# Forming the pseudoinverse's norms, diagonal blocks and transposes between the last residual heads

## The chip, the cores and the metric

The kernel runs on all 8 cores of one Trainium2 chip, as one program launched once. Each core has its own TensorE (PE; PEld is its weight load), VectorE (DVE), ScalarE (ACT), GpSimd (POOL) and SyncE (SP), each with its own queue of instructions, tied together by semaphores. The metric is the device time of the slowest core in microseconds (us), median of the runs; lower is better.

## The reference, cut to what matters

The input is 32 images of 128 channels by 48 x 48 = 2304 tokens. A dynamic convolution block is added to it (group norm, then a 3 x 3 convolution whose weights come from each image), and then a Nystrom attention with 8 heads of 16, 64 landmarks and a residual convolution of 33 taps along the tokens:

```
q_land, k_land = means of q, k over 36 tokens each            # 64 landmarks
attn1, attn2, attn3 = softmax(q k_land^T), softmax(q_land k_land^T), softmax(q_land k^T)
abs_x = |attn2|;  col = abs_x.sum(-1);  row = abs_x.sum(-2)
z = attn2^T / (max(col) * max(row))                            # maxima over ALL images and heads
for 6 times:  xz = x z;  z = 0.25 z (13 I - xz (15 I - xz (7 I - xz)))
out = attn1 z (attn3 v) + residual_conv(v);  out = out W_out + b_out
```

The two maxima run over the attention matrices of all 32 images. Each core therefore computes the convolution block and the 64 x 64 landmark attention of all 32 images, and the rest only for its own 4.

## The kernel before

The program has three phases, each a block in which every engine has its own written-out order of instructions; a barrier of all engines stands between two phases.

**Convolution phase** (`phase_conv`). 32 images stream through; of each the landmark attention is kept for the last 8 (tile `XALL`, two heads stacked on the 128 partitions, four pairs side by side), its exponential sums `SM`, their reciprocals `RC`, and column maxima `RM` (one column per four images). At the end of the phase `last_rounds` holds, for every engine, a hand-written order in which the first own image's projections (k, v, q), the landmark maxima and the residual convolution are mixed with the last images' statistics. Its end is this: TensorE runs `column_sums(7)` (L887), heads 0 to 3 of the residual convolution (`residual`, two accumulated matmuls per head, L927 and L928), `landmark_shift` (four transposes of one column, L936), heads 4 to 7. Each fp32 matmul is two passes in the trace. ScalarE copies each head out (`residual_out`, L694) and the shift rows (L703) in the same order. VectorE ends with `column_max(7)` (L479) and `landmark_maxima` (L498). These matmuls go round through PSUM banks 0 to 5; banks 6 and 7 hold the statistics and landmark scores of the streaming images.

**Pseudoinverse phase** (`phase_pinv`). Its entry, before the change: VectorE forms `cs` = `SM` x `RC` (L1123), and the maxima `rm` and `cm` along the free axis, copies the own images' matrices from `XALL` into block-diagonal tiles `XD[j]` (L1130, two halves for each of 4 slots j; the rest of `XD` was zeroed early in the convolution phase, as was that of `BD`), and fills a part of `Q` (`start_p`, L1121). TensorE turns `cm` and `rm` into rows (L1271, L1272), transposes the four pairs of each `XD[j]` into PSUM bank 2j+1 (`turn`, L1253), and ScalarE copies each result into `XT[j]` (`turned`, L1195), which lay on the tiles `U`. VectorE takes the two maxima from PSUM (L1135, L1136), multiplies them and takes the reciprocal (L1140); TensorE spreads it over all partitions (L1277), VectorE copies it to `INV` (L1142). TensorE's order is: maxima, four `turn`, the spreading matmul, then `first_a(j)`, the first product of each slot (`XT` by `XT`, L1247; every product of the phase has this line). ScalarE scales each by `INV` (L1206) into `AD`, VectorE copies the diagonal blocks into `Q` (`start_a`, L1149), and the 24 ticks of the iteration follow (6 iterations by 4 slots).

**Attention phase** (`phase_attention`). The four own images one after another; out goes an image at a time.

The part of TensorE's order at the end of the convolution phase that matters:

```
column_sums(B // 4 - 1)
for h in range(NH // 2):
    residual(h)
landmark_shift()
for h in range(NH // 2, NH):
    residual(h)
```

Of the kernel before, what the change touches and what calls it, by code (L numbers as in the profile page):

```python
# [7 lines left out]
ALU = mybir.AluOpType  # L8
ACT = mybir.ActivationFunctionType
AX = mybir.AxisListType  # L10
# [3 lines left out]
B, C, HH, WW = 32, 128, 48, 48  # L14
# [5 lines left out]
NH, DH = 8, 16  # L20
LM = 64
SEG = N // LM
PAIRS = NH // 2
# [114 lines left out]
def phase_conv(nc, g):  # L138
# [8 lines left out]
    with ExitStack() as ph:  # L147
# [75 lines left out]

        PAIR = (B - 2, B - 1)
        gsegp = t_("gsegp", [C, 2])
        kbdp = hx[:, 0:2 * NH * LM].rearrange("p (i h j) -> p i h j", i=2, h=NH)
        free1, free2 = sum1[:].rearrange("p m s -> p (m s)"), sum2[:].rearrange("p m s -> p (m s)")
        exp_ = [free1[:, PAIRS * LM * i:PAIRS * LM * (i + 1)].rearrange("p (a j) -> p a j", a=PAIRS) for i in range(2)]
# [163 lines left out]
        def _(dve):  # L392
# [95 lines left out]
            def landmark_max(c, pairs=range(PAIRS)):  # L488

                for p in pairs:  # L490
                    bank, before = USE["m3", c * PAIRS + p]
                    dve.wait_ge(d_ready[bank], before + 1)
                    v.tensor_reduce(pm3[:, p, c:c + 1], PS[:, bank, 0:CW], axis=AX.X, op=ALU.max).then_inc(d_free[bank], 1)

            def landmark_maxima():
# [41 lines left out]
            def last_rounds():  # L537

                t = B - 1
                residual(t, 0)  # L540
                residual(t, 1)
                values_out(0)
                residual(t, 2)
                residual(t, 3)
                column_max(t // 4 - 1)
                statistics(t)
                last_sums(t)
                landmark_sums(t - 1)
# [12 lines left out]
                softmax_factor_pair(0)  # L561
                landmark_max(1)
                softmax_factor(t - 2)
                landmark_max(2)
                softmax_factor_pair(1)
                values_out(5)
                landmark_max(3)
                landmark_max(4)
                landmark_max(5)
                column_max(B // 4 - 1)  # L570
                landmark_maxima()

            def one(t):

# [34 lines left out]
        def _(act):  # L609
# [86 lines left out]
            def landmark_shift():  # L696

                for j in range(2):
# [4 lines left out]
                        last = a.copy(land_shift[row:row + 1, :], PS[0:1, bank, 128 * p:128 * (p + 1)])  # L703
                    last.then_inc(d_free[bank], 1)

            def landmarks_pair_out():

                act.wait_ge(e_land, 1)
                a.copy(qkp, pS[:, 0:4 * LM].rearrange("p (t i j) -> p t i j", t=2, i=2)).then_inc(e_qk, 1)
# [9 lines left out]
            def last_rounds():  # L719
# [28 lines left out]
                for h in range(NH // 2):  # L748
                    residual_out(h)
                landmark_shift()  # L750
                for h in range(NH // 2, NH):
                    residual_out(h)

            def one(t):

# [29 lines left out]
        def _(pe):  # L785
# [158 lines left out]
            mm(PS[0:CM, F_BANK, 0:WW], K[:, K_ON:K_ON + CM], neg[:], start=True, stop=True)  # L944
            mm(PS[128 - CM:128, F_BANK, 512 - WW:512], K[:, K_ON:K_ON + CM], neg[:], start=True, stop=True)

            def group_stats_pair():

                pe.wait_ge(x1_mean, B)
# [21 lines left out]
            def last_rounds():  # L971
# [38 lines left out]
                for h in range(NH // 2):  # L1010
                    residual(h)
                landmark_shift()
                for h in range(NH // 2, NH):
                    residual(h)

            def one(t):

# [34 lines left out]
def phase_pinv(nc, g):  # L1052
# [8 lines left out]
    with ExitStack() as ph:  # L1061
# [3 lines left out]
        AD = [t(f"AD{j}", square) for j in range(SLOTS)]  # L1065
        Q, CQ, U, V = ([t(f"{n}_{j}", stacked) for j in range(SLOTS)] for n in ("Q", "CQ", "U", "V"))
        W = V
        XT = [tile[:].rearrange("p a t j -> p a (t j)") for tile in U]
        cs = t("cs", [128, B, PAIRS])
        cm, rm, row = t("cm", [128, 1]), t("rm", [128, 1]), t("row", [1, 4])  # L1070

        m_cols, m_rows, m_inv, m_bc, m_ready = (
            s(n) for n in ("m_cols", "m_rows", "m_inv", "m_bc", "m_ready"))
        (x_here, x_turned, xt_here, a0_ps, a0_taken, a_here, q_here, p_here, c_ps, c_here, b_here, u_here, v_here, w_here, q_ps, z_ps) = (
            s("p_" + n) for n in ("x_here", "x_turned", "xt_here", "a0_ps", "a0_taken", "a_here", "q_here", "p_here", "c_ps", "c_here", "b_here",
                                  "u_here", "v_here", "w_here", "q_ps", "z_ps"))
        pool_gate = s("p_pool_gate")
        halves = [slice(0, LM), slice(LM, 2 * LM)]
# [1 line left out]
        def bank(n):  # L1080

            return PS[:, n, :].rearrange("p (a j) -> p a j", a=PAIRS)
# [33 lines left out]
        def _(dve):  # L1116
# [6 lines left out]
            v.tensor_tensor(cs[:], SM[:], RC[:], ALU.mult)  # L1123
            v.tensor_reduce(rm[:], RM[:], axis=AX.X, op=ALU.max).then_inc(m_cols, 1)
            v.drain()
            v.tensor_reduce(cm[:], cs[:].rearrange("p b a -> p (b a)"), axis=AX.X, op=ALU.max).then_inc(m_cols, 1)

            for j in range(SLOTS):
                for h in halves:
                    last = v.tensor_copy(XD[j][h, :, h], XALL[h, MINE + j:MINE + j + 1, :].rearrange("p b (a j) -> p (b a) j", a=PAIRS))  # L1130
                last.then_inc(x_here, 1)
            for j in range(SLOTS):
                start_p(j)
            dve.wait_ge(m_rows, 1)
            v.tensor_reduce(row[:, 0:1], PS[0:1, 0, 0:128], axis=AX.X, op=ALU.max)  # L1135
            v.tensor_reduce(row[:, 1:2], PS[0:1, 0, 128:256], axis=AX.X, op=ALU.max)  # L1136
            v.drain()
            v.tensor_tensor(row[:, 2:3], row[:, 0:1], row[:, 1:2], ALU.mult)
            v.drain()
            v.reciprocal(row[:, 3:4], row[:, 2:3]).then_inc(m_inv, 1)  # L1140
            dve.wait_ge(m_bc, 1)
            v.tensor_copy(INV[:], PS[:, 0, 256:257]).then_inc(m_ready, 1)  # L1142
            v.drain()

            def start_a(j):

# [42 lines left out]
        def _(act):  # L1189
            a = nc.scalar  # L1190

            def turned(j):

                act.wait_ge(x_turned, j + 1)
                a.copy(XT[j], bank(2 * j + 1)).then_inc(xt_here, 1)  # L1195

            def diagonal(dst, src):

                for h in halves:
# [24 lines left out]


            for j in range(SLOTS):
                turned(j)
            act.wait_ge(m_ready, 1)
            for j in range(SLOTS):
                first_a(j)  # L1230
            step_c(0)
            step_c(1)
# [8 lines left out]
        def _(pe):  # L1241
# [8 lines left out]
            def turn(j):  # L1250

                for p in range(PAIRS):
                    last = nc.tensor.transpose(PS[:, 2 * j + 1, 2 * LM * p:2 * LM * (p + 1)], XD[j][:, p, :], ident)  # L1253
                last.then_inc(x_turned, 1)

            def first_a(j):

                pe.wait_ge(xt_here, j + 1)
                heads(2 * j + 1, XT[j], XT[j]).then_inc(a0_ps, 1)

            def step_c(n):
# [8 lines left out]
            pe.wait_ge(m_cols, 2)  # L1270
            nc.tensor.transpose(PS[0:1, 0, 0:128], cm[:], ident)  # L1271
            nc.tensor.transpose(PS[0:1, 0, 128:256], rm[:], ident).then_inc(m_rows, 1)  # L1272
            for j in range(SLOTS):
                pe.wait_ge(x_here, j + 1)
                turn(j)
            pe.wait_ge(m_inv, 1)
            mm(PS[:, 0, 256:257], K[0:1, K_ON:K_ON + 128], row[:, 3:4], start=True, stop=True).then_inc(m_bc, 1)  # L1277

            def step_q(n):

# [756 lines left out]
```

## Time and profile before

| | |
|---|---|
| time, median of 3 runs | 706.33 us (706.16 to 723.34) |
| profiled execution: its own time, its span | 705.82 us, 704.0 us (core 4, the slowest) |
| spans of the eight cores | 699.2 to 704.0 us |
| busy PE, DVE, ACT, POOL | 89%, 76%, 76%, 52% of the span |
| convolution phase; pseudoinverse; attention (core 4) | to 372.7; 373.0 to 441.1; 441.3 to 704.0 us |
| first product of the pseudoinverse on TensorE | starts at 378.56 us |

The span is the time from the slowest core's first to its last instruction. Instructions are shown with start, duration, engine, source line, operation, output and input tiles; "idle before" is how long the engine had nothing to do and what released it. Several like instructions in a row are merged into one row, with their count. A matmul's end is modelled, and its row reaches past the start of the next one; the weight loads (PEld) give the pace. PEclk is the granted TensorE clock of a stretch as a share of 2.4 GHz.

### The profile page before, as it was taken

What the parts mean: (1) busy time and instruction counts of PE and PEld (TensorE: products, weight loads), DVE (VectorE), ACT (ScalarE), POOL (GpSimd) and SP (SyncE); (2) the same over time, 40 slices, a digit from 0 to 9 for tenths busy, and PEclk for the clock granted to TensorE, in tenths of its full rate; (3) what the DMA queues carried; (4) which work ended last, traced back from release to release, by engine and by line L of the source; (5) the groups of instructions that cost most, each with busy time, mean ns of one, the idle gap of its engine ahead of it and who ended that gap; (6) DMA issues with size and microseconds to landing.
All of it is one profiled execution on the core that took longest, in us unless ns stands there. A gap on an engine that the chain in (4) does not pass through costs nothing. (4 is left out here: it accounts for less than half of the span.)

```text
span 704.0 us, 18279 instructions; the slowest of 8 cores (699.2 to 704.0 us)
## 1 busy us (share of the span) xinstructions
PE 624.2 (89%) x7020; PEld 356.9 (51%) x7052; DVE 535.4 (76%) x1141; ACT 532.0 (76%) x1189; POOL 364.1 (52%) x341
## 2 busy tenths in 40 slices
PE   0899899889999999999697998799989998999896
PEld 0444444444444444445456888554554455445532
DVE  2598888888889888886566999568656865685568
ACT  3589999999999999998574987756575657565643
POOL 2389888988889888896632542032203220322002
PEclk9999999999999999999899999999999999999999
DMA  8433323362233322300000000000010001001001
GB/s 254 154 137 135 130 86 125 137 193 95 111 137 135 134 92 114 136 1 2 1 1 0 1 2 1 3 1 2 17 54 1 1 27 45 2 1 42 28 3 68
DMA packets 8086, 45.96 MB, mean 65 GB/s; under 512 B 704, under 2 KB 3008, under 8 KB 3520
## 3 DMA queue, kind: packets, MB, share of 16 engines
q1 hardware_dynamic: 8000, 44.79, 18.1%
q8 instruction: 57, 0.93, 0.6%
q14 instruction: 29, 0.24, 0.1%
HBM read 40.07 MB, written 4.72 MB: 64 GB/s over the span
## 5 line engine op out<-in xcount | busy, mean ns | idle before, releaser
L825 PE MATMUL PS<-c_FP,c_Wd 128*64 128x288 f32 x768 | 108.1, 416 | 0.7 <-ACT c_FP L645 0.7
L399 DVE SCALAR_TENSOR_TENSOR X<-PS,c_bias_o,XV 128x576 f32<-128x576 f32 x128 | 98.2, 802 | 2.1 <-PE PS L794 2.1
L271 POOL TENSOR_TENSOR c_hx<-XV 128x1152 f32<-128x1152 f32 x32 | 86.4, 2700 | 2.3 <-DVE c_wcs L438 2.0
L431 DVE TENSOR_REDUCE c_raw<-XV 128x3 f32<-128x768 f32 x96 | 86.9, 930 | 0.0
L1505 DVE TENSOR_REDUCE M<-PS 128x8 bf16<-128x512 f32 x72 | 46.4, 686 | 47.6 <-remote 44.8
L812 PE MATMUL PS<-XV,c_wcs 128*32 128x384 f32 (+1 forms) x768 | 78.3, 498 | 1.1 <-ACT c_FP L645 0.2
L278 POOL TENSOR_TENSOR c_sum<-X 128x1152 f32<-128x1152 f32 x31 | 71.0, 2290 | 4.9 <-issue 4.6
L618 ACT ACTIVATE junk<-XV 128x2304 bf16<-128x2304 f32 x32 | 68.8, 2151 | 3.2 <-DMA XV<-in_x 1.9
L825 PEld LDWEIGHTS PS<-c_FP,c_Wd 128*64 128x64 f32 x768 | 52.0, 137 | 35.3 <-ACT c_FP L645 3.4
L645 ACT ACTIVATE c_FP<-PS,c_fb 128x384 f32<-128x384 f32 x96 | 53.8, 607 | 17.4 <-PE PS L812 17.3
L1457 POOL TENSOR_TENSOR X<-X,Z 128x384 f32<-128x384 f32 x23 | 23.0, 1001 | 82.9 <-ACT Z L1670 82.9
L630 ACT ACTIVATE junk<-X 128x2304 bf16<-128x2304 f32 x31 | 65.5, 2114 | 0.0
L1540 DVE RECIPROCAL rec<-PS 128x384 f32<-128x384 f32 x23 | 58.7, 2554 | 8.7 <-PE PS L1835 8.7
L1630 ACT ACTIVATE E<-PS 128x768 f32<-128x768 f32 x48 | 38.9, 823 | 34.2 <-PE PS L1809 34.2
L794 PE MATMUL PS<-c_Y,c_T 32*128 32x288 f32 x512 | 55.5, 447 | 0.0
L284 POOL TENSOR_TENSOR c_sum<-c_sum 128x576 f32<-128x576 f32 x31 | 40.7, 1312 | 25.5 <-DVE c_xl L443 24.8
L1622 ACT ACTIVATE E<-PS 128x1024 f32<-128x1024 f32 x36 | 36.9, 1025 | 14.9 <-PE PS L1743 14.8
L1330 POOL COPY VH<-XV 32x408 f32<-32x408 f32 (+1 forms) x24 | 11.9, 495 | 64.8 <-ACT XV L1652 63.3
L1111 POOL TENSOR_SCALAR V<-Q 128x512 f32<-128x512 f32 x24 | 20.1, 837 | 44.7 <-DVE Q L1172 22.7
L623 ACT ACTIVATE c_junkm<-c_hx 128x1152 bf16<-128x1152 f32 x32 | 38.8, 1212 | 0.7 <-POOL c_hx L271 0.7
L671 ACT ACTIVATE c_ex<-PS,c_nmx 128x64 f32<-128x64 f32 x120 | 35.9, 313 | 1.3 <-DVE c_nmx L469 1.1
L794 PEld LDWEIGHTS PS<-c_Y,c_T 32*128 32x128 f32 x512 | 26.4, 183 | 19.3 <-issue 19.2
(232 smaller groups left out, 1489.4 us busy)
## 6 DMA issues: line engine op xcount, KB each, us to landing
XV<-in_x SPq DMA_DIRECT2D x32, 1152.0 KB, 5.9
out<-X SPq DMA_DIRECT2D x3, 1152.0 KB, 4.3
out<-X SPq DMA_DIRECT2D x1, 768.0 KB, 3.2
c_T<-in_tables SPq DMA_DIRECT2D x1, 609.5 KB, 10.5
TM<-in_skew SPq DMA_DIRECT2D x1, 512.0 KB, 8.8
TNP<-in_skew SPq DMA_DIRECT2D x1, 384.0 KB, 11.0
out<-X SPq DMA_DIRECT2D x2, 192.0 KB, 1.9
K<-in_consts SPq DMA_DIRECT2D x1, 377.0 KB, 8.1
```

The lines of the kernel that those rows point to most:

```text
L271: p.tensor_tensor(hx[:], X[:, u % XRING, 0:N // 2], X[:, u % XRING, N // 2:N], ALU.add).then_inc(x_half, 1)
L278: p.tensor_tensor(sum1[:], seg[:, :, 0:SEG // 2], seg[:, :, SEG // 2:SEG], ALU.add)
L399: v.scalar_tensor_tensor(out_rows(X1[:, b % MINE, :], half, par), PS[:, O_BANK + par:O_BANK + par + 3:2, 0:YCOLS].rearrange("p h (i w) -> ...
L431: v.tensor_reduce(raw2[:, n % 2, KK * k:KK * (k + 1)], part, axis=AX.XY, op=ALU.max)
L618: a.activation(junk[:, int(u == 1)], src, ACT.Square, scale=N ** -0.5, accum_out=st[:, u % 2, 2:3])
L630: a.activation(sink, src, ACT.Square, scale=N ** -0.5, accum_out=st[:, b % 2, 3:4]).then_inc(x1_squared, 1)
L645: a.activation(FP[:, per * c:per * (c + 1), 1:WW + 1], PS[:, f_bank(c), F_COLS[c]].rearrange("p (i w) -> p i w", w=WW), ACT.Relu, bias=fb[ ...
L794: last = mm(PS[:, O_BANK + q, 0:YCOLS], wfz[rows, q, :], Y[rows, b % 2, YCOLS * half:YCOLS * (half + 1)], start=True, stop=True)
L812: last = mm(dst[:, WW * (first - per * c):WW * (last_ - per * c)], wcs[:, m % 2, :], rows[:, r0:r0 + 2 * (last_ - first) - 1:2, :], start= ...
L825: last = mm(PS[64 * h:64 * (h + 1), Y_BANK + half, Y_COLS], Wd[:, m % 2, 64 * dx:64 * (dx + 1)], FP[:, i0:i0 + 2 * per - 1:2, dx:dx + WW], ...
L1505: v.tensor_reduce(bass.AP(groups.tensor, groups.offset, [list(groups.ap[0]), [ROWS, PAIRS], [1, 2]]), PS[:, AUX[bank], :].rearrange("p (g ...
L1540: v.reciprocal(rec[:], PS[:, DEN_BANK, 0:CW]).then_inc(den_free, 1)
```

## The change

The entry of the pseudoinverse phase is moved into `last_rounds` of the convolution phase. On VectorE `norm_maxima`, four `diagonal_blocks(j)` and `norm_inverse` follow `landmark_maxima`. On TensorE `turn_maxima` follows `landmark_shift`, `turn_blocks(j)` stands before each of heads 4 to 7, and `spread_inverse` stands behind head 7. On ScalarE `turned(j)` stands before each copy of heads 4 to 7. The maxima and the spread value use PSUM bank 7, and all four blocks bank 6, each block waiting for ScalarE's copy of the one before. `XT` lies on the tiles `BD` in place of `U`. In the pseudoinverse phase `first_a` waits for nothing but the barrier, and ScalarE's scaling no longer waits for `INV`; `start_p` stays there. Arithmetic and instruction counts are the same.

```diff
@@ phase_conv @@
+        cs, cm, rm, row = t_("cs", [128, B, PAIRS]), t_("cm", [128, 1]), t_("rm", [128, 1]), t_("row", [1, 4])
+        INV, XD = g["INV"], g["XD"]
+        XT = g["BD"]
...
@@ phase_conv, vector @@
+            def norm_maxima():
+                v.tensor_tensor(cs[:], SM[:], RC[:], ALU.mult)
+                v.tensor_reduce(rm[:], RM[:], axis=AX.X, op=ALU.max).then_inc(m_cols, 1)
+                v.drain()
+                v.tensor_reduce(cm[:], cs[:].rearrange("p b a -> p (b a)"), axis=AX.X, op=ALU.max).then_inc(m_cols, 1)
+            def diagonal_blocks(j):
+                if j == 0:
+                    dve.wait_ge(l_xs, B - 2)
+                if MINE - j <= 2:
+                    dve.wait_ge(e_xs[j - (MINE - 2)], 1)
+                for h in (slice(0, LM), slice(LM, 2 * LM)):
+                    last = v.tensor_copy(XD[j][h, :, h], XALL[h, MINE + j:MINE + j + 1, :].rearrange("p b (a j) -> p (b a) j", a=PAIRS))
+                last.then_inc(x_here, 1)
+            def norm_inverse():
+                dve.wait_ge(m_rows, 1)
...
+                v.reciprocal(row[:, 3:4], row[:, 2:3]).then_inc(m_inv, 1)
+                dve.wait_ge(m_bc, 1)
+                v.tensor_copy(INV[:], PS[:, 7, 256:257])
...
                 landmark_maxima()
+                norm_maxima()
+                for j in range(MINE):
+                    diagonal_blocks(j)
+                norm_inverse()
@@ phase_conv, scalar @@
+            def turned(j):
+                act.wait_ge(x_turned, j + 1)
+                a.copy(XT[j][:].rearrange("p a j -> p (a j)"), PS[:, 6, :]).then_inc(xt_here, 1)
...
                 landmark_shift()
-                for h in range(NH // 2, NH):
-                    residual_out(h)
+                for j in range(MINE):
+                    turned(j)
+                    residual_out(NH // 2 + j)
@@ phase_conv, tensor @@
+            def turn_maxima():
+                pe.wait_ge(m_cols, 2)
+                nc.tensor.transpose(PS[0:1, 7, 0:128], cm[:], g["ident"])
+                nc.tensor.transpose(PS[0:1, 7, 128:256], rm[:], g["ident"]).then_inc(m_rows, 1)
+            def turn_blocks(j):
+                pe.wait_ge(x_here, j + 1)
+                if j:
+                    pe.wait_ge(xt_here, j)
+                for p in range(PAIRS):
+                    last = nc.tensor.transpose(PS[:, 6, 2 * LM * p:2 * LM * (p + 1)], XD[j][:, p, :], g["ident"])
+                last.then_inc(x_turned, 1)
+            def spread_inverse():
+                pe.wait_ge(m_inv, 1)
+                mm(PS[:, 7, 256:257], K[0:1, K_ON:K_ON + 128], row[:, 3:4], start=True, stop=True).then_inc(m_bc, 1)
...
                 landmark_shift()
-                for h in range(NH // 2, NH):
-                    residual(h)
+                turn_maxima()
+                for j in range(MINE):
+                    turn_blocks(j)
+                    residual(NH // 2 + j)
+                spread_inverse()
@@ phase_pinv: the same steps removed on all three engines; what waits changes in these places @@
-        XT = [tile[:].rearrange("p a t j -> p a (t j)") for tile in U]
+        XT = BD
...
-                turned(j)
-            act.wait_ge(m_ready, 1)
-            for j in range(SLOTS):
                 first_a(j)
...
-                pe.wait_ge(xt_here, j + 1)
                 heads(2 * j + 1, XT[j], XT[j]).then_inc(a0_ps, 1)
```

## Rows read from the trace of the kernel before

**Rows 1.** The page, busy us by engine, share of the span, instructions.

```profile
PE 624.2 (89%) x7020; PEld 356.9 (51%) x7052; DVE 535.4 (76%) x1141; ACT 532.0 (76%) x1189; POOL 364.1 (52%) x341
```

**Rows 2.** Busy time by stretch, core 4: stretch, length, five engines (instructions), PEclk, DMA, GB/s.

```profile
362.90:372.70 9.80, 9.35 (x45) 6.37 (x44) 1.45 (x5) 4.97 (x14) 0.00 (x0) 1.00 0.01 2
372.70:378.56 5.86, 3.20 (x20) 2.05 (x20) 4.45 (x19) 2.35 (x4) 0.00 (x0) 1.00 0.01 1
```

**Rows 3.** Order of time, core 4, end of convolution phase: start, us, engine, line, operation [idle before].

```profile
364.27 0.18 DVE L498 TENSOR_REDUCE m<-pm 128x4 f32<-128x24 f32 x1
...
365.84 0.44 PEld L928 LDWEIGHTS PS<-VH,TNP 128*128 128x128 f32 x2
...
366.86 0.44 PEld L928 LDWEIGHTS PS<-VH,TNP 128*128 128x128 f32 x2
...
367.37 0.08 PEld L936 LDWEIGHTS PS<-K,m 128*1 128x1 f32 x1
...
367.62 0.30 PEld L936 LDWEIGHTS PS<-K,m 128*1 128x1 f32 x3 [0.17 <-issue]
...
367.95 0.30 PEld L927 LDWEIGHTS PS<-XV,TM 128*128 128x128 f32 x2
...
368.11 1.06 ACT L703 CAST land_shift<-PS 1x128 bf16<-1x128 f32 x4
...
371.58 0.67 PE L928 MATMUL PS<-VH,TNP 128*128 128x288 f32 x2
372.29 0.40 ACT L694 COPY XV<-PS 128x288 f32<-128x288 f32 x1 [0.62 <-PE PS L928]
```

**Rows 4.** Order of time, core 4, entry of the pseudoinverse phase.

```profile
372.99 0.29 DVE L1123 TENSOR_TENSOR cs<-SM,RC 128x128 f32<-128x128 f32 x1 [8.54 <-PEq L147]
...
373.65 2.44 DVE L1130 COPY XD<-XALL 64x256 f32<-64x256 f32 x8
...
373.78 0.27 PE L1271 MATMUL PS<-K,cm 128*1 128x128 f32 x1 [1.54 <-DVE cm L1126]
...
373.89 0.27 PE L1272 MATMUL PS<-K,rm 128*1 128x128 f32 x1
374.28 0.42 PEld L1253 LDWEIGHTS PS<-K,XD 128*128 128x128 f32 x4 [0.41 <-DVE XD L1130]
...
374.98 2.45 ACT L1195 COPY U<-PS 128x512 f32<-128x512 f32 x4 [2.29 <-PE PS L1253]
...
376.12 0.90 DVE L1121 COPY Q<-K 128x256 f32<-128x256 f32 x4
...
376.94 0.27 DVE L1135 TENSOR_REDUCE row<-PS 1x1 f32<-1x128 f32 x1
...
378.05 0.15 DVE L1140 RECIPROCAL row<-row 1x1 f32<-1x1 f32 x1 [0.43 <-issue]
...
378.26 0.38 PE L1277 MATMUL PS<-row,K 1*128 1x1 f32 x2 [1.46 <-DVE row L1140]
...
378.67 0.16 DVE L1142 COPY INV<-PS 128x1 f32<-128x1 f32 x1 [0.47 <-PE PS L1277]
```

**Rows 5.** Order of time, core 4, barrier between pseudoinverse and attention phase.

```profile
437.08 3.97 DVE L1156 TENSOR_SCALAR XALL<-PS,INV 64x256 f32<-64x256 f32 x8
...
441.35 0.29 PE L1740 MATMUL PS<-land_shift,ONb 1*128 1x256 bf16 x4 [1.63 <-PEq L1061]
```

**Rows 6.** Order of time, core 4: first products on TensorE (TensorE's matmuls alone), ScalarE's first scalings.

```profile
378.56 3.84 PE L1247 MATMUL PS<-U 128*128 128x128 f32 x32
...
379.82 1.52 ACT L1206 ACTIVATE AD<-PS,INV 128x512 f32<-128x512 f32 x2 [2.40 <-PE PS L1247]
```

**Rows 7.** The same on core 7: order of time of TensorE's matmuls, busy time by stretch.

```profile
375.74 5.46 PE L1247 MATMUL PS<-U 128*128 128x128 f32 x32
...
376.00:380.00 4.00, 4.00 (x24) 4.00 (x24) 1.15 (x5) 1.38 (x2) 0.62 (x1) 0.59 0.00 0
```

**Rows 8.** Busy time by stretch, core 4, a stretch before the end of the convolution phase.

```profile
340.00:345.00 5.00, 3.78 (x18) 3.06 (x16) 2.15 (x12) 2.61 (x13) 1.48 (x3) 0.67 0.01 2
```

More of the change, by code:

```diff
@@ L225, in phase_conv @@
         gsegp = t_("gsegp", [C, 2])
+        cs, cm, rm, row = t_("cs", [128, B, PAIRS]), t_("cm", [128, 1]), t_("rm", [128, 1]), t_("row", [1, 4])
+        INV, XD = g["INV"], g["XD"]
+        XT = g["BD"]
+        m_cols, m_rows, m_inv, m_bc, x_here, x_turned, xt_here = (
+            s(n) for n in ("m_cols", "m_rows", "m_inv", "m_bc", "x_here", "x_turned", "xt_here"))
         kbdp = hx[:, 0:2 * NH * LM].rearrange("p (i h j) -> p i h j", i=2, h=NH)
@@ L493, in landmark_max @@
                     v.tensor_reduce(pm3[:, p, c:c + 1], PS[:, bank, 0:CW], axis=AX.X, op=ALU.max).then_inc(d_free[bank], 1)
+            def norm_maxima():
[13 more added lines that the diff above has]
+                dve.wait_ge(m_rows, 1)
+                v.tensor_reduce(row[:, 0:1], PS[0:1, 7, 0:128], axis=AX.X, op=ALU.max)
+                v.tensor_reduce(row[:, 1:2], PS[0:1, 7, 128:256], axis=AX.X, op=ALU.max)
+                v.drain()
+                v.tensor_tensor(row[:, 2:3], row[:, 0:1], row[:, 1:2], ALU.mult)
+                v.drain()
+                v.reciprocal(row[:, 3:4], row[:, 2:3]).then_inc(m_inv, 1)
+                dve.wait_ge(m_bc, 1)
+                v.tensor_copy(INV[:], PS[:, 7, 256:257])
             def landmark_maxima():
@@ L1067, in phase_pinv @@
         W = V
-        XT = [tile[:].rearrange("p a t j -> p a (t j)") for tile in U]
[L1069 to L1075, printed above, removed]
+        XT = BD
+        (a0_ps, a0_taken, a_here, q_here, p_here, c_ps, c_here, b_here, u_here, v_here, w_here, q_ps, z_ps) = (
+            s("p_" + n) for n in ("a0_ps", "a0_taken", "a_here", "q_here", "p_here", "c_ps", "c_here", "b_here",
                                   "u_here", "v_here", "w_here", "q_ps", "z_ps"))
@@ L1121, in start_p @@
                 v.tensor_copy(Q[j][:, :, 1, :], K[:, K_SI:K_SI + LM].unsqueeze(1).to_broadcast([128, PAIRS, LM]))
[L1123 to L1126, printed above, removed]
-            for j in range(SLOTS):
-                for h in halves:
-                    last = v.tensor_copy(XD[j][h, :, h], XALL[h, MINE + j:MINE + j + 1, :].rearrange("p b (a j) -> p (b a) j", a=PAIRS))
-                last.then_inc(x_here, 1)
             for j in range(SLOTS):
                 start_p(j)
[L1134 to L1143, printed above, removed]
             def start_a(j):
@@ L1190, in _ @@
             a = nc.scalar
-            def turned(j):
-                act.wait_ge(x_turned, j + 1)
-                a.copy(XT[j], bank(2 * j + 1)).then_inc(xt_here, 1)
             def diagonal(dst, src):
@@ L1226, in _ @@
             for j in range(SLOTS):
-                turned(j)
-            act.wait_ge(m_ready, 1)
-            for j in range(SLOTS):
                 first_a(j)
@@ L1248, in heads @@
                 return last
[L1250 to L1254, printed above, removed]
             def first_a(j):
-                pe.wait_ge(xt_here, j + 1)
                 heads(2 * j + 1, XT[j], XT[j]).then_inc(a0_ps, 1)
@@ L1268, in step_c @@
                 heads(2 * j, AD[j], flat_pairs(Q[j])).then_inc(c_ps, 1)
[L1270 to L1277, printed above, removed]
             def step_q(n):
```

## The prediction

> **What bounds the kernel now.** I read the busy shares first, then the busy time by stretch around the moved steps, and last the order of time there. TensorE is busy for 89% of the span [rows 1], but what the change touches is one seam, the end of the convolution phase and the entry into the pseudoinverse phase, and there two limits follow each other. From 362.90 to 372.70 TensorE is busy for 9.35 of 9.80 us while VectorE is busy for 1.45 and ScalarE for 4.97 [rows 2]: the eight residual heads run on TensorE back to back, one every 1.02 us (the second weight load of two neighbouring heads starts at 365.84 and 366.86 [rows 3]). From 372.70 to 378.56 TensorE is busy for only 3.20 of 5.86 us, all of it transposes and a one-column matmul [rows 2]. There the reader is to see a chain in which each engine waits for another [rows 4]: the norms on VectorE at 372.99, their transposes on TensorE at 373.78, the four blocks copied, turned and copied out (to 377.43), the maxima on VectorE from 376.94, the inverse spread by TensorE at 378.26, and only then, at 378.56, the first product. So in the first stretch VectorE has nothing to do after 364.45 [rows 3], and in the second TensorE waits for it. Both stretches are wholly on the path: every later tick needs the first product.
>
> **What is removed.** ScalarE's last head copy ends at 372.29 + 0.40 = 372.69 [rows 3] and the phase's first instruction starts at 372.99 [rows 4], so the barrier between the phases costs 0.30 us. The next barrier, into the attention phase, has nearly the same price on TensorE itself: VectorE's last instruction ends at 437.08 + 3.97 = 441.05 and TensorE's first matmul starts at 441.35, again 0.30 [rows 5]. After the change the first product has nothing to wait for but that barrier, since the transposed blocks and the inverse are formed before it. From 372.69 to 378.56 are 5.87 us; less the 0.30 that stays, 5.57 us go.
>
> What follows the first product keeps its distances. ScalarE takes the first product at 379.82, 1.26 us after its start [rows 6], and no longer has to wait for the inverse. VectorE's four start copies of Q (0.90 us in all [rows 4]) now stand at the entry of the phase, under the first product and its copy: they are done 0.90 us in, and VectorE is next wanted when ScalarE's first scaling ends (1.52 us for two, 0.76 each [rows 6]), 1.26 + 0.76 = 2.02 us in. If that cover were gone they would cost their 0.90.
>
> **What is added, on TensorE between the heads.** VectorE's share costs nothing: norms and four block copies took 372.99 to 376.09 [rows 4], that is 3.1 us, and would run from 364.45 [rows 3] to about 367.6; TensorE asks for the first of them only after the shift transposes, at 367.95. It is covered by heads 1 to 3; without that cover it would cost up to the 3.1. Nothing else is queued behind it on VectorE, as the old maxima come before it. The inverse (maxima to reciprocal, 376.94 to 378.20, 1.26 us [rows 4]) would run near 368.5 to 370 under heads 4 and 5. SP and GpSimd get nothing new, and no DMA is moved.
>
> TensorE's share lengthens the bound stretch one for one:
>
> The two transposes of the maxima: they start 0.11 us apart (373.78 and 373.89 [rows 4]). The nearest whole group is the shift's own four one-column transposes with their waits, 367.37 to 367.95, 0.58 us [rows 3]. Lower bound 0.2, upper 0.6; I take 0.3, half that group.
>
> Four block groups: four weight loads in a row take 0.42 us, and the old groups followed each other every 0.61 (2.45 of ScalarE copies over four, paced by VectorE's block copies, 2.44 over four) [rows 4]. Lower bound 0.42, upper 0.61 each. The wait instructions in front of each are what I don't see; the shift group shows a gap of 0.17 us of that kind between its first and second load [rows 3]. I take 0.55, so 4 x 0.55 = 2.2 (1.7 to 2.4).
>
> The single bank: block j+1 may be turned only when ScalarE has copied out block j, and ScalarE's copy of block 0 stands behind the four shift copies that end at 368.11 + 1.06 = 369.17 [rows 3]. With a copy of at most 0.61 (a quarter of 2.45 [rows 4]) it ends at 369.78. TensorE reaches the second group at 367.95 + 0.3 + 0.55 + 1.02 = 369.82. So the head just covers it, for this block and more easily for the others (0.61 and one head copy of 0.40 in 1.57 us). With a semaphore's delay I take 0.1 in all (0 to 0.2). Here the Trainium skill speaks against the change: "Perfetto Trace Analysis", section Matmuls, wants independent groups to rotate through PSUM banks, so that the copying out of one overlaps the next. The old code used four banks, the new one uses one. By that rule the cover is lost altogether; that is the first rival below. I go by the rows, as a head stands between any two groups.
>
> The inverse's spreading matmul stands behind the last head. From its start to the end of VectorE's copy were 378.26 to 378.83, 0.57 us [rows 4]. Behind the last head it could start at 371.58 + 0.51 = 372.09 in the old times [rows 3] and end at 372.66, as ScalarE's head copy does at 372.69. I take 0.1 for a wait (0 to 0.4).
>
> Sum: 0.3 + 2.2 + 0.1 + 0.1 = 2.7 us, with bounds 1.9 and 3.6. Net 2.7 - 5.57 = -2.9 us (-3.7 to -2.0). The profiled execution took 705.82 us around its span of 704.0; it would take 702.9. The median of the runs shown is 706.33, 0.5 higher; I forecast 703.4 against it, with 702.6 to 704.3 as this case's own range.
>
> **Rivals.** First, the other side: the copy out of the single bank takes the place of the chain that was removed. If each block went its round alone, it would be 0.42 of transposes, 0.28 until ScalarE starts (374.70 to 374.98), 0.61 of copy, and ScalarE's head copy of 0.40 ahead of the next [rows 3, 4], 1.71 us each, 6.8 for four, 7.2 with the 0.3 and the 0.1 of the maxima and the spreading: 7.2 - 5.57 = +1.6, 707.9 us. It decides from 1.29 us for each block, where (5.57 - 0.4)/4 is used up. For it: the order on TensorE and ScalarE is fixed. Against it: 1.02 us of head lie in each round.
>
> Second, the clock. On this core the granted clock stayed at 1.00 (2.4 GHz) through the sparse stretch and after it [rows 2]. On core 7 it fell after the same stretch of transposes and waits, to 0.59 on average from 376 to 380, in part at 1.2 GHz, and the same 32 passes took 5.46 us where this core took 3.84 [rows 6, 7]: 1.62 us. If the new mixture of heads and transposes brings the slowest core such a fall, it pays about 1.6 of the 2.9 back: 705.0. Beside it stands the Trainium skill, "TensorE: Matmul & The Clock Gate", section "Part 4: PE-mode transpose", by which the full clock does not engage for transposes; core 7 agrees with it, and the 1.00 of this core through the same transposes [rows 2] does not. What it would do here is the same fall, at the same price. Against a fall: heads fill two thirds of that time, and the sparse stretch is gone. Core 4 itself had 0.67 from 340 to 345 [rows 8], when its work was thin.
>
> Third, a spell at 1.2 GHz that the slowest core has elsewhere falls away or is shorter, since everything later is 3 us earlier: 1.6 more gained, 701.8.
>
> Fourth, the change doesn't do what it says: the barrier's entry hides as much again, because TensorE was not ready at 373 either (its first instruction came at 373.78 [rows 4], and nothing shows that it could have been earlier), and blocks cost their upper bound: 5.57 - 0.8 - 3.6 = 1.2 gained, 705.1; with the 0.5 between median and profile this can't be told from nothing.
>
> **How the numbers follow.** Forecast 0.74, single bank 0.05, clock 0.10, spell gone 0.06, little done 0.05. The range 701.7 to 705.2 takes the forecast's bounds, the clock and the spell, and leaves the single bank and half of the little-done case out, with half of the tails. A measurement of this kernel tells 2% (14 us) from no change; the whole stretch that is removed is 5.9 us, so faster by over 2% has 0.01, slower 0.01 (a first rival together with a fallen clock all through the heads), within 2% 0.98.
>
> **What would show it.** The last head copy of the phase should end about 2.6 us later against the first head's start, the four block groups should stand between heads 4 to 7 with 0.42 of weight loads and 0.1 to 0.2 of pause each, and the first product should start 0.3 us after the barrier's last engine, with ScalarE's first scaling 1.26 us behind. Wrong would be: TensorE waiting for ScalarE's block copies by more than 0.2 us in all, VectorE's copy of the inverse ending later than the last head copy by more than 0.4, the first product more than 0.5 after the phase's first instruction, or a clock under 1.00 between the shift and the first tick.

## The result and the profile after

The changed kernel takes 702.39 us (median of 5, 701.37 to 702.75) beside 706.33 for the kernel before: ratio 0.9943, 95% interval 0.9925 to 0.996, 2.8 to 5.3 us less. Two runs of the kernel before, 723.34 and 753.83 us, fell in a slower state of the chip and are left out of the ratio. On the scale of 2% the result is no change; it is clear of noise.

To compare like with like I use one distance, called the seam: from the start of VectorE's last column maximum to the start of the first product of the pseudoinverse. In the trace of the kernel before (order of time, core 4: start, us, engine, line, operation) it begins at

```profile
363.76 0.41 DVE L479 TENSOR_REDUCE RM<-PS 128x1 f32<-128x256 f32 x1
```

and ends with the product at 378.56 [rows 6]: 14.80 us. In the changed kernel, order of time on the slowest core, now core 7:

```profile
363.18 0.41 DVE L484 TENSOR_REDUCE RM<-PS 128x1 f32<-128x256 f32 x1
...
363.78 0.28 DVE L502 TENSOR_TENSOR c_cs<-SM,RC 128x128 f32<-128x128 f32 x1
...
364.43 2.44 DVE L514 COPY XD<-XALL 64x256 f32<-64x256 f32 x8
...
367.37 0.08 PEld L994 LDWEIGHTS PS<-K,c_cm 128*1 128x1 f32 x1
...
367.54 1.06 ACT L741 CAST land_shift<-PS 1x128 bf16<-1x128 f32 x4
...
367.59 0.47 PEld L1003 LDWEIGHTS PS<-K,XD 128*128 128x128 f32 x4
...
368.02 0.30 PEld L971 LDWEIGHTS PS<-XV,TM 128*128 128x128 f32 x2
...
368.62 0.65 PE L972 MATMUL PS<-VH,TNP 128*128 128x288 f32 x2
368.62 0.59 ACT L747 COPY BD<-PS 128x512 f32<-128x512 f32 x1
...
369.32 0.42 PEld L1003 LDWEIGHTS PS<-K,XD 128*128 128x128 f32 x4 [0.51 <-issue]
369.35 0.63 PE L1003 MATMUL PS<-K,XD 128*128 128x128 f32 x4
369.70 0.30 PEld L971 LDWEIGHTS PS<-XV,TM 128*128 128x128 f32 x2
...
370.01 0.59 ACT L747 COPY BD<-PS 128x512 f32<-128x512 f32 x1 [0.31 <-PE PS L1003]
...
370.32 0.67 PE L972 MATMUL PS<-VH,TNP 128*128 128x288 f32 x2
370.71 0.48 PEld L1003 LDWEIGHTS PS<-K,XD 128*128 128x128 f32 x4 [0.20 <-issue]
370.83 0.60 PE L1003 MATMUL PS<-K,XD 128*128 128x128 f32 x4
...
371.16 0.30 PEld L971 LDWEIGHTS PS<-XV,TM 128*128 128x128 f32 x2
...
372.61 0.30 PEld L971 LDWEIGHTS PS<-XV,TM 128*128 128x128 f32 x2
...
373.83 0.38 PE L1009 MATMUL PS<-c_row,K 1*128 1x1 f32 x2
373.94 0.40 ACT L732 COPY XV<-PS 128x288 f32<-128x288 f32 x1 [0.43 <-PE PS L972]
374.25 0.16 DVE L527 COPY INV<-PS 128x1 f32<-128x1 f32 x1 [5.43 <-PE PS L1009]
...
374.71 1.08 DVE L1183 COPY Q<-K 128x256 f32<-128x256 f32 x4 [0.30 <-PEq L147]
374.71 3.81 PE L1282 MATMUL PS<-BD 128*128 128x128 f32 x32 [0.50 <-PEq L147]
375.88 0.69 ACT L1244 ACTIVATE AD<-PS,INV 128x512 f32<-128x512 f32 x1 [1.54 <-PE PS L1282]
```

The seam is now 374.71 - 363.18 = 11.53 us, 3.27 less. The reader is to see four things. VectorE's norms and block copies (363.78 to 366.87) run under heads 1 to 3, as the first weight load for the maxima comes at 367.37. The four block groups (L1003) stand between the heads: from load of head 5 to load of head 6, 369.70 to 371.16, are 1.46 us, and to head 7 another 1.45, where a head alone took 1.02 [rows 3]. Before block 1, at 369.32, the weight loads pause 0.51 us and before block 2 only 0.20; each time the load follows the end of ScalarE's copy of the block before (369.21 and 370.60) by 0.11. The longer pause holds up the matmuls, as the block's first starts 0.73 us behind the head's last (368.62 to 369.35); the shorter one does not, as there it is the 0.51 (370.32 to 370.83) by which a head's two matmuls follow each other. And the first product starts 0.30 after VectorE's copy of the inverse (374.41), with nothing between but the barrier; the chain of [rows 4] is gone. In busy time, from the weight load of `column_sums`, where the first stretch of [rows 2] begins too, to the first product's first weight load (columns as in [rows 2]):

```profile
362.33:374.68 12.35, 11.80 (x65) 8.32 (x65) 5.14 (x21) 7.32 (x18) 0.00 (x0) 1.00 0.01 1
```

TensorE now works 11.80 of 12.35 us; before, it worked 9.35 of 9.80 and then 3.20 of 5.86 [rows 2].

### The profile page after: what moved, and what is told of

Same layout as the page of the kernel before. It is cut to its first block and busy times, and to the rows that moved or that the text cites. A ratio compares the mean times of both kernels' runs of the same rounds, so it can differ in the third digit from the quotient of the medians.

```text
span 699.6 us, 18312 instructions; the slowest of 8 cores (695.7 to 699.6 us)
## 1 busy us (share of the span) xinstructions
PE 626.8 (90%) x7052; PEld 355.6 (51%) x7052; DVE 535.0 (76%) x1141; ACT 532.0 (76%) x1189; POOL 364.3 (52%) x341
## 5 line engine op out<-in xcount | busy, mean ns | idle before, releaser
L869 PE MATMUL PS<-c_FP,c_Wd 128*64 128x288 f32 x768 | 106.5, 411 | 0.7 <-ACT c_FP L683 0.7
```

The costliest lines, as they stand in the source:

```text
L869: last = mm(PS[64 * h:64 * (h + 1), Y_BANK + half, Y_COLS], Wd[:, m % 2, 64 * dx:64 * (dx + 1)], FP[:, i0:i0 + 2 * per - 1:2, dx:dx + WW], ...
```

## The experiments

Three profiles of the changed kernel (24 cores) show a seam of 11.52 or 11.53 on every core, two of the kernel before (16 cores) 14.77 to 14.81. So one profile resolves hundredths of a microsecond in the seam, where the time of a run scatters by more than 1 us. The table has seams and the duration of the first 32 passes of products (four slots, four pairs, two passes each); where cores differ, both groups are given. The times are medians, or single runs; in brackets stands the kernel before on the same chip.

| kernel | seam, us | first 32 passes, us | time, us (kernel before) |
|---|---|---|---|
| before; before_again | 14.77 to 14.81 | 3.84; 5.46 on 1 core of 16 | 706.33; 705.94 (705.86) |
| after; after_again; e_change | 11.52 to 11.53 | 3.81 | 702.39 (706.33); 701.87 (705.86); 702.78 (705.79) |
| e_norms | 12.50 to 12.52 | 3.74 | 703.89 (705.76) |
| e_blocks | 14.52; 14.73 to 14.76 on 5 cores | 3.84 on 2 cores, 5.46 to 6.64 on 6 | 710.06 (705.76) |
| e_serial | 14.41 to 14.43; 16.06 and 16.08 on 2 cores | 3.81 | 708.84 (705.76) |
| e_twice | 13.00 to 13.01 | 3.81 | 703.29 (705.76) |
| e_early | 11.69 to 11.70 | 3.81 | 702.88 (705.86) |
| e_gap | 21.25 to 21.29 | 5.17 to 6.76 on all 8 | 716.65 (705.86) |
| e_first | 11.26 to 11.27 | 3.81 | 703.19 (705.79) |
| e_fill | 14.65 to 14.66 | 3.84 | 705.6 (705.79) |

**Each half alone.** First the norms alone moved, the blocks back in the pseudoinverse phase:

```diff
@@ end of the convolution phase, TensorE @@
                 turn_maxima()
-                for j in range(MINE):
-                    turn_blocks(j)
-                    residual(NH // 2 + j)
+                for h in range(NH // 2, NH):
+                    residual(h)
                 spread_inverse()
@@ pseudoinverse phase, TensorE; VectorE and ScalarE likewise @@
+            for j in range(SLOTS):
+                pe.wait_ge(x_here, j + 1)
+                for p in range(PAIRS):
+                    last = nc.tensor.transpose(PS[:, 2 * j + 1, 2 * LM * p:2 * LM * (p + 1)], XD[j][:, p, :], ident)
+                last.then_inc(x_turned, 1)
```

> The norms and the inverse stay at the end of the convolution phase, the four diagonal blocks, their transposes and copies go back into the pseudoinverse phase (into banks 1, 3, 5, 7 as before). The seam is the time from the start of VectorE's last column maximum to the start of the first product: 14.80 us in the kernel before and 11.53 in the changed one, on every core. Sum theory: the heads stay undisturbed (8.93 to the last head copy, plus 0.22 for the maxima and 0.07 for the inverse), then 0.30 of barrier, and the four blocks paced by VectorE (0.65 to the first group, 0.61 each, 0.42 for the last) put the first product 3.0 after the barrier: seam 12.5, 2.3 of the 3.3 us. Rival, that the gain comes from the blocks and the norms only hide behind them: seam 14 or more.

Measured 12.51, as expected. Core 3, order of time, VectorE's copies, the first and last block group, the first products:

```profile
372.85 2.45 DVE L1184 COPY XD<-XALL 64x256 f32<-64x256 f32 x8 [0.30 <-PEq L147]
373.50 0.42 PEld L1313 LDWEIGHTS PS<-K,XD 128*128 128x128 f32 x4 [1.22 <-DVE XD L1184]
...
375.36 0.42 PEld L1313 LDWEIGHTS PS<-K,XD 128*128 128x128 f32 x4 [0.20 <-DVE XD L1184]
375.75 3.65 PEld L1286 LDWEIGHTS PS<-BD 128*128 128x128 f32 x32
```

The blocks are paced by VectorE and put the first product's load 2.90 after the phase's first instruction. So the norms account for 2.29 of the 3.27 us, the blocks for 0.98 on top. Then the blocks alone, with the norms and the inverse back at the head of the pseudoinverse phase:

```diff
@@ end of the convolution phase, TensorE @@
-                turn_maxima()
                 for j in range(MINE):
                     turn_blocks(j)
                     residual(NH // 2 + j)
-                spread_inverse()
@@ pseudoinverse phase, TensorE, ahead of first_a @@
+            pe.wait_ge(m_cols, 2)
+            nc.tensor.transpose(PS[0:1, 0, 0:128], cm[:], ident)
+            nc.tensor.transpose(PS[0:1, 0, 128:256], rm[:], ident).then_inc(m_rows, 1)
+            pe.wait_ge(m_inv, 1)
+            mm(PS[:, 0, 256:257], K[0:1, K_ON:K_ON + 128], row[:, 3:4], start=True, stop=True).then_inc(m_bc, 1)
```

> The other half: blocks, transposes and copies stay between the heads, the norms and the inverse go back into the pseudoinverse phase, in the old order (spread before the first product). Sum theory: the heads are longer by 4 x 0.43 and one wait of 0.4, so the phase starts near 11.2 after the column maximum; there the chain of norms (0.73), transposes (0.44), the four start copies ahead of the maxima (to 1.63), the inverse (1.26) and the spreading (0.36) puts the first product 3.25 later: seam 14.4, 0.4 of the 3.3 us. The two parts would then not add up to the whole but to less. Rival, that the parts add: 11.53 + 2.3 = 13.8 or less.

The seam came out near the sum (14.52 where the clock held), so the halves don't add: alone, the blocks gain 0.28, since the norms take nearly as long without them. What was not expected is that the kernel got slower than the one before, 710.06 us. On core 0, order of time and then busy time by stretch (before the last two columns, which are DMA, stands PEclk):

```profile
376.38 0.27 PE L1319 MATMUL PS<-K,cm 128*1 128x128 f32 x1 [1.54 <-DVE cm L1186]
...
378.37 0.58 PE L1322 MATMUL PS<-row,K 1*128 1x1 f32 x2 [1.61 <-DVE row L1195]
...
378.88 6.63 PE L1295 MATMUL PS<-BD 128*128 128x128 f32 x32
```

```profile
374.88:378.88 4.00, 0.89 (x5) 0.58 (x5) 2.14 (x11) 0.40 (x1) 0.00 (x0) 0.88 0.01 2
378.88:385.34 6.46, 6.46 (x33) 6.46 (x33) 1.52 (x6) 2.06 (x3) 1.23 (x2) 0.54 0.00 0
```

TensorE waits 1.54 us for the norms, does two transposes (the second is left out here), and waits another 1.61 for the inverse; the granted clock falls, and the 32 passes take 6.63 us at a mean clock of 0.54, that is nearly all at 1.2 GHz, where they took 3.84 [rows 6]. This is the fall of core 7 in [rows 7], on six cores of eight. It costs more than the up to 2.8 us in the products: on the fallen cores the ticks behind them take 60.0 to 60.2 us in place of 59.1. Core 0, the slowest, has a seam of 14.76, as long as before; so the products and the ticks make up 3.8 of the 4.3 us by which this run is slower than the kernel before.

**Where the fall of the clock comes from.** Two experiments, one that lengthens the idle stretch of the kernel before, and one that fills that of e_blocks:

```diff
@@ e_gap: kernel before, VectorE @@
-            for j in range(SLOTS):
+            for j in (*range(SLOTS),) * 5:
+                v.drain()
                 start_p(j)
             dve.wait_ge(m_rows, 1)
@@ e_fill: e_blocks, TensorE, between the maxima and the spreading @@
+            for p in (*range(PAIRS), *range(PAIRS)):
+                mm(PS[:, 6, 2 * LM * p:2 * LM * (p + 1)], XT[0][:, p, :], XT[0][:, p, :], start=True, stop=True)
             pe.wait_ge(m_inv, 1)
```

> The kernel before with VectorE's four start copies of Q made five times (16 copies more, with a drain ahead of each), which lengthens the stretch in which TensorE has nothing to do before the first product. Sum theory: 16 x 0.225 and the drains, the first product about 3.8 later, seam 18.6. Clock theory: the fall that one core of eight had then comes on most or all cores, the first 32 passes take 5.4 us or more in place of 3.84. Rival, that core 7's fall was unrelated to the thin stretch: at most one core of eight, 3.84 on the others.

> The kernel with only the blocks moved (where the granted clock fell on six cores of eight in the first products), with eight fp32 products of 128 columns issued by TensorE between the transposes of the maxima and the spreading matmul, into a bank that nobody reads; about 1.8 us of work inside a wait of 2. Clock theory, that the fall comes from TensorE doing nothing while the inverse is formed: clock 1.00 in the first products, 3.84 us for their 32 passes on seven or eight cores, seam 14.5 as without the filler. Rival, that it comes from the transposes between the heads: it falls on most cores again, 5.4 to 6.7 us for the 32 passes.

e_gap fell on all eight cores (the edit was dearer than I had sized it: a copy with its drain took 0.36 us, not 0.23, so the seam is 21.3). Core 4, busy time from the phase's last head copy to the first product, and over the first products:

```profile
373.32:385.68 12.36, 3.41 (x20) 2.26 (x20) 9.43 (x35) 2.35 (x4) 0.00 (x0) 0.83 0.00 1
385.68:392.26 6.58, 6.58 (x33) 6.58 (x33) 1.63 (x7) 2.06 (x3) 1.23 (x2) 0.53 0.00 0
```

e_fill fell on none. Core 5, order of time, then the same two stretches:

```profile
375.03 1.95 PE L1322 MATMUL PS<-BD 128*128 128x128 f32 x16
...
377.22 3.84 PE L1295 MATMUL PS<-BD 128*128 128x128 f32 x32
```

```profile
373.71:377.22 3.51, 2.41 (x21) 2.25 (x21) 2.14 (x11) 0.00 (x1) 0.00 (x0) 1.00 0.01 2
377.22:380.89 3.67, 3.67 (x33) 3.67 (x33) 1.58 (x5) 2.07 (x3) 0.62 (x1) 1.00 0.02 4
```

With the same transposes between the heads and the same wait for the inverse (the filler costs the seam 0.14), the clock stays at 1.00 once TensorE has work in that wait; the 1.54 us for the norms it still spends idle. So the fall belongs to the stretch in which TensorE waits, not to the transposes between the heads, and the changed kernel, which has no such stretch, showed none on 24 cores. One limit: e_blocks and e_fill are one profile each, on different chips. e_twice below, on the chip of e_blocks, has twice the transposes between the heads and no fall; e_gap has its comparison, before_again with no fall on eight cores, on its own chip.

**The single bank.** The four block groups one behind another, ahead of head 4, with the same bank and the same instructions:

```diff
@@ TensorE; ScalarE likewise with turned and residual_out @@
                 for j in range(MINE):
                     turn_blocks(j)
-                    residual(NH // 2 + j)
+                for h in range(NH // 2, NH):
+                    residual(h)
```

> The changed kernel with the four block transposes one behind the other ahead of head 4, and ScalarE's four block copies ahead of its head copies; the same single bank, the same instructions. Theory, that the heads cover the copy out of the single bank: uncovered, a block goes its round of 0.42 transposes, 0.28 to ScalarE, 0.59 copy and 0.11 back, 1.4 us in place of 0.44, so three rounds add about 3.0: seam 14.5, nearly that of the kernel before. Rival, that the copy out of one bank costs nothing in any order, or that it is already paid in the changed kernel: seam 11.5 to 12.

Seam 14.41 on six cores, 2.9 more than the changed kernel and nearly the old 14.80. Core 0, TensorE's weight loads of the last three groups:

```profile
368.50 0.42 PEld L1004 LDWEIGHTS PS<-K,XD 128*128 128x128 f32 x4 [1.26 <-issue]
369.89 0.42 PEld L1004 LDWEIGHTS PS<-K,XD 128*128 128x128 f32 x4 [0.97 <-issue]
371.28 0.42 PEld L1004 LDWEIGHTS PS<-K,XD 128*128 128x128 f32 x4 [0.98 <-issue]
```

They follow each other every 1.39 us, with 0.97 of pause. On two cores the clock fell behind these pauses as well; core 1, a block's copy, the next group, and a head's weight loads, 0.82 where they took 0.44 [rows 3]:

```profile
370.79 0.59 ACT L747 COPY BD<-PS 128x512 f32<-128x512 f32 x1 [0.81 <-PE PS L1004]
371.49 0.42 PEld L1004 LDWEIGHTS PS<-K,XD 128*128 128x128 f32 x4 [0.98 <-issue]
...
373.92 0.82 PEld L973 LDWEIGHTS PS<-VH,TNP 128*128 128x128 f32 x2
```

So the heads between the groups are what makes one bank enough.

**Whether TensorE sets the pace.** Each block's transposes done twice:

```diff
-                for p in range(PAIRS):
+                for p in (*range(PAIRS), *range(PAIRS)):
                     last = nc.tensor.transpose(PS[:, 6, 2 * LM * p:2 * LM * (p + 1)], XD[j][:, p, :], g["ident"])
```

> The changed kernel with each block's four transposes done twice into the same place (16 transposes more). Theory, that TensorE sets the pace of the heads and transposes cost it 0.42 a group: four groups add 1.7, of which 0.25 falls into the wait before block 1 that the changed kernel has anyway (0.39): seam 13.0. Rival, that ScalarE or the waits set the pace between the heads and TensorE has slack there: seam under 12. If the clock doesn't hold through more transposes, a granted clock under 1.00 between 366 and 376 and a seam over 14.

Seam 13.01, as expected. Core 0, loads of blocks 0 and 1 and of the head behind each:

```profile
366.01 0.90 PEld L1003 LDWEIGHTS PS<-K,XD 128*128 128x128 f32 x8
366.88 0.30 PEld L971 LDWEIGHTS PS<-XV,TM 128*128 128x128 f32 x2
...
367.89 0.87 PEld L1003 LDWEIGHTS PS<-K,XD 128*128 128x128 f32 x8 [0.22 <-issue]
368.73 0.30 PEld L971 LDWEIGHTS PS<-XV,TM 128*128 128x128 f32 x2
```

A doubled group takes 0.87 from its first load to the head's (366.01 to 366.88), 0.44 more than in the changed kernel, one for one. The pause before block 1 has shrunk to 0.22: ScalarE's copy comes early enough to hold up no matmul.

**The pause before block 1, and a version that avoids it.** First with two edits at once:

```diff
+                turn_blocks(0)
                 landmark_shift()
                 turn_maxima()
-                for j in range(MINE):
+                residual(NH // 2)
+                for j in range(1, MINE):
                     turn_blocks(j)
+                    if j == MINE - 1:
+                        spread_inverse()
                     residual(NH // 2 + j)
-                spread_inverse()
```

> The changed kernel with block 0 turned ahead of the landmark shift (and copied out ahead of the shift's rows), and the inverse spread ahead of head 7. Theory: the 0.39 us in which TensorE waits before block 1, because ScalarE's copy of block 0 stands behind the shift's four row copies, and the 0.07 by which VectorE's copy of the inverse ends after the last head copy, both go: seam 11.07 in place of 11.53, the time 4.4 us under the kernel before where the changed one is 3.9 under it. Rival, that the wait only moves to the next block or to the shift: seam 11.5.

Seam 11.70, worse by 0.17, where 11.07 was expected. Core 2, loads of block 1, of block 2 and the head behind it, of block 3, the spreading matmul and head 7:

```profile
370.25 0.60 PEld L1005 LDWEIGHTS PS<-K,XD 128*128 128x128 f32 x4
...
371.82 0.48 PEld L1005 LDWEIGHTS PS<-K,XD 128*128 128x128 f32 x4 [0.20 <-issue]
...
372.27 0.30 PEld L973 LDWEIGHTS PS<-XV,TM 128*128 128x128 f32 x2
...
373.28 0.48 PEld L1005 LDWEIGHTS PS<-K,XD 128*128 128x128 f32 x4 [0.20 <-issue]
...
373.93 0.29 PEld L1011 LDWEIGHTS PS<-c_row,K 1*128 1x128 f32 x2 [0.17 <-issue]
...
374.24 0.30 PEld L973 LDWEIGHTS PS<-XV,TM 128*128 128x128 f32 x2
```

The early block did its part: block 1 starts without a pause. But the spreading matmul, which I had counted as free anywhere, takes TensorE's time: from block 3's first load to the head's are 0.96 us (373.28 to 374.24), where block 2 has 0.45 (371.82 to 372.27), so 0.51, a little more than the 0.48 that the next expectation counts. Behind the last head all but 0.07 of it hides under ScalarE's head copy. So the first edit alone:

```diff
+                turn_blocks(0)
                 landmark_shift()
                 turn_maxima()
-                for j in range(MINE):
+                residual(NH // 2)
+                for j in range(1, MINE):
                     turn_blocks(j)
                     residual(NH // 2 + j)
                 spread_inverse()
```

> The changed kernel with block 0 alone turned and copied out ahead of the landmark shift; the inverse is spread behind head 7 again. Moving the spreading ahead of head 7 had put its 0.48 us on TensorE's path, where behind the last head all but 0.07 is hidden, while the pause before block 1 had shrunk by 0.28. Sum theory: seam 11.53 - 0.28 = 11.25, the fastest version, 0.3 us under the changed kernel (too little for the comparison of times, plain in the seam). Rival, that the seam of 11.70 came from the early block: seam 11.6 or more.

Seam 11.26, 0.27 under the changed kernel. Core 1, the copy of block 0, the loads of block 1 and head 5:

```profile
367.77 0.59 ACT L747 COPY BD<-PS 128x512 f32<-128x512 f32 x1
...
368.95 0.60 PEld L1005 LDWEIGHTS PS<-K,XD 128*128 128x128 f32 x4
...
369.52 0.30 PEld L973 LDWEIGHTS PS<-XV,TM 128*128 128x128 f32 x2
```

The copy now ends at 368.36, 0.59 us before the load, and there is no pause ahead of block 1, although the same two wait instructions stand there. So the pauses in the changed kernel are waits for ScalarE's copy and not the price of the wait instructions.

In time it can't be told from the changed kernel: 703.19, ratio 0.9963 (0.9951 to 0.9975), beside e_change on the same chip with 702.78, 0.9959 (0.9944 to 0.9974).

**The kernels once more.**

> The kernel before once more, to see its eight cores a second time. Theory: seam 14.80 on every core; the first 32 passes of products take 3.84 us on most cores, and 5.4 on one or two where the granted clock falls behind the sparse stretch, as on core 7 in the first profile (1 of 8). Rival, that this fall is no matter of the sparse stretch: none here, or falls elsewhere in the seam.

> The changed kernel once more. Theory: seam 11.53 on every core and the first 32 passes of products 3.8 us on every core, no fall of the clock between the shift and the first tick. The rest of the difference between the kernels (3.9 measured, 3.27 in the seam) lies before the last column maximum and after the first tick and differs from core to core and from run to run by some tenths to 2 us. Rival, that the changed kernel has also a shorter convolution phase or shorter ticks: the mean over the cores of the time to the column maximum, or of the ticks, lower by 0.5 or more in both profiles of the changed kernel than in both of the kernel before.

> The changed kernel itself, timed on the same chip as the others of this call. Theory: seam 11.53 on every core, no fall of the clock in the seam, the time 3.3 to 4.2 us under the kernel before. Rival, that the 3.9 of the first measurement is more than the seam and lasts: 3.9 again with the same surplus over 3.27 before the column maximum or behind the first tick.

The kernel before showed no fall of the clock the second time, where one or two cores were expected; that is the sign that the rival named. So its single fall, on 1 core of 16, is not shown by itself to come from the sparse stretch: what speaks for that is e_gap, which lengthens the stretch. The first measurement of the times gave 3.9 us and the last 2.9 (705.79 x 0.0041), under the 3.3 to 4.2 that were expected; the seam's 3.27 (ratio 0.9954) lies in both intervals.

Means over the cores, in order of the profiles (before, before_again; after, after_again, e_change): to the column maximum 362.02, 362.84; 361.85, 362.25, 361.81 us; first product to first tick 3.88, 3.67; 3.65, 3.65, 3.65; the ticks 59.25, 59.07; 59.03, 59.04, 59.03; the attention phase 262.15, 262.16; 261.97, 261.84, 261.77. Only the seam differs by more than the profiles of one kernel differ, apart from a few hundredths in the ticks and 0.2 to 0.4 in the attention phase. There single cores lie between 261.0 and 264.3 over all runs, according to the clock they were granted at its end (1.00 to 0.98 on the phase's mean), so I take that for scatter; it isn't shown that it is nothing else. The core of the fallen clock (5.30 in place of 3.67 to the first tick, 60.33 in place of 59.1 in the ticks) is in the mean of the first profile of the kernel before.

## Why the prediction was right, and where it missed

The forecast was 703.4 us and the range 701.7 to 705.2; 702.39 lies in it, but below the forecast's own bounds (702.6 to 704.3), in the part that the range had taken in for the third rival. The gain in the seam is 3.27 where the sum said 2.9. The other 0.6 of the 3.9 us have no term in the sum, and the last measurement (2.9) did not repeat them. That the first time lies in the range therefore owes something to luck, as the width there was taken for a rival that did not come; it is the seam that bears the sum out.

**What is removed** (5.57) was right: the barrier costs 0.30 from the last engine, and the first product has nothing else to wait for. The fourth rival fell, as TensorE was ready with the barrier. The start copies of Q are covered: they end at 375.79, and VectorE is next wanted at 376.57. Two distances came out a little other than said: the copies took 1.08 us and not 0.90, and ScalarE took the first product after 1.17 and not 1.26.

**VectorE's share** was right; it ends at 366.87, 0.5 ahead of TensorE's first need.

**The size of the block groups** was too high: 0.55 each, where the rows after show 0.43 to 0.44 (a head with its block 1.46 and 1.45, less 1.02). I had added a pause for the wait instructions, which e_first does not show. The maxima were 0.22 (367.37 to 367.59), not 0.3. In all, 2.30 were added (to VectorE's last copy) and not 2.7; the block groups are the term that was mis-sized, some 1.74 in place of 2.2 (0.22 + 1.74 + 0.27 for the bank + 0.07 for the spreading = 2.30).

**The wait for the single bank** was the step that failed: "the head just covers it", 0.1 and at most 0.2 in all, and more than 0.2 was named as a sign of being wrong. Block 1 costs 0.27. The copy of block 0 ends at 369.21, as worked out from ScalarE's side; but the load follows only 0.11 behind it, and TensorE came some 0.2 sooner than worked out, as the maxima and block 0 were shorter than I took them. Two terms that I had sized too high hid a third. e_first removes 0.27 by order alone, which shows it. The waits before blocks 2 and 3 cost nothing, as the rows after show; a second bank in place of the new order was not tried.

**The first rival** had a mechanism that exists, but it is not what happens in the changed kernel, and its price was too high. In e_serial, where nothing stands between the groups, a block goes its round in 1.39 us, not 1.71, as no head copy lies in the round. That is over the prediction's point of 1.29, yet the seam is still 0.38 shorter than before, since only three of the four rounds are waited for. "Perfetto Trace Analysis" of the Trainium skill, section Matmuls, is borne out where the groups stand together in one bank; where other work stands between them, breaking it costs 0.27 in all.

**The clock.** It stayed at 1.00 in the changed kernel's seam on all 24 cores. The reason given against a fall, that the sparse stretch is gone, is supported by e_gap, e_blocks and e_fill. "TensorE: Matmul & The Clock Gate" of the Trainium skill, section "Part 4: PE-mode transpose", let one expect a fall with more transposes; e_twice has 32 between the heads, and the clock stayed at 1.00 (2.4 GHz) on all cores, so the measurement decides against it here. The prediction underrated the stake on the other side: it priced a fall at 1.6 us, the loss of core 7 in the 32 passes. But that core lost 1.2 more in the ticks (60.33 in place of 59.1), and e_blocks lost 2.8 in the passes on its worst cores (6.64 - 3.84) and came out 4.3 us slower than the kernel before.

**The third rival** did not come: on the slowest core of either kernel the granted clock is 0.91 from 345 to 365 us, 1.00 from 365 to 668, and under 1.00 behind that (0.90 before and 0.79 after, from 668 to 676). No spell of low clock went away.

**The spreading** was right: VectorE's copy ends at 374.41, 0.07 behind ScalarE's head copy (0.1 forecast).

## What to carry to other kernels

A chain of small steps between engines at the head of a phase is worth moving into the tail of the phase before, where the engine that set its pace stays busy: here 5.57 us of chain became 2.30 us, of which some 1.96 are work of TensorE and the rest waits. Move all of it: the blocks alone gained 0.28 in the seam and, with TensorE waiting for what was left, lost some 4 us where the clock fell. Put other work between uses of one PSUM bank, and look which engine's queue the copy out of it stands in, as four short row copies ahead of it cost 0.3 us.

## What the runs showed of the hardware that was not expected

The granted clock can fall within a short wait. In e_blocks TensorE had 1.54 us of nothing, two transposes and again 1.61 us of nothing, and six cores of eight ran the following products in 5.46 to 6.64 us in place of 3.84; eight matmuls without use, put into the second wait, kept 3.84 on all eight cores (of another chip). An fp32 matmul of one column, two passes with two weight loads, issued between two heads, cost TensorE 0.51 us in e_early, more than 4 transposes of 128 columns (0.44). And a pause of the weight loads is not yet a loss: 0.20 before block 2 cost nothing, as the matmul before it was still running, while 0.51 before block 1 cost 0.27.
